# Pairs of rounded score matmuls on two row groups in the last part of an LSTM-and-attention kernel

## The chip, the cores and the metric

The kernel runs on one core of one Trainium2 chip. The metric is the device time of one execution in microseconds (us). The engines are TensorE (PE in the profile; its weight loads are PEld), VectorE (DVE), ScalarE (ACT), GpSimd (POOL) and the queue of SyncE (SP). Scores accumulate in PSUM, which the kernel divides into eight banks of 128 rows by 512 numbers.

## The reference, cut to what matters

A residual LSTM is followed by a residual attention with 16 heads of 16 features; an image key and value stand ahead of the 1024 words.

```python
x = x + lstm(x, cond, Wx, Wh, b)                  # 2 sequences, 1024 steps, 256 features
q, k, v = split_heads(x @ c_attn_w + c_attn_b)
k, v = concat([k_img, k]), concat([v_img, v])
scores = einsum('bhqd,bhkd->bhqk', q, k) / sqrt(16)
scores = where(kj <= qi + 1, scores, -10000.0) + mask
x = x + softmax(scores) @ v @ c_proj_w + c_proj_b
```

## The kernel before

The sequence is cut into eight phases of 128 steps (BLOCK). While the LSTM runs through one phase, the attention of the block of 128 queries before it is worked in, in eight bodies, one for each tile; a tile is four heads of one sequence, and each head has 32 partitions (LANES) of the operands. The LSTM's own steps form the long first stretch, which the change leaves as it is. What it touches is the last part: the attention of the eighth block, after the last LSTM step, in nine turns, `last_body(i, m, front)`. Turn i finishes tile i and begins tile m = i + 1. The first turn (i = -1) finishes the last tile of the block before and begins tile 0; the seven turns after it are alike; the ninth only finishes.

A softmax needs the maximum of each row ahead of the exponentials. For this the scores are made twice: once rounded (operands of type fp32r), only for the maximum, and once exactly, transposed, with the maximum as a further feature. The rounded scores of a tile are eight units u: `half = u // 4` says which 512 keys, `j = u % 4` which head. One unit is one matmul of 32 by 128 weights with 512 columns (`rounded_scores`, L344), on the row group of its head, that is on 32 of the 128 rows of the array. Where it holds the last block of keys (half 1), a causal mask is added by a matmul with the identity over the full array (L347). DVE takes the row maximum of each unit (`maxima`, L1031). Units alternate between two banks, `gp[0]` and `gp[1]`, so unit u waits on the maximum of unit u - 2 (semaphore `last_max`). The order on each engine is written out by hand:

- PE in a turn like the second: k and q projected (L582, L583), the sum of exponentials of the tile before (L612), the first four blocks of exact scores of tile i (L358), the reciprocals spread (L597), units 0 and 1, the output product (L603), an image product (L683), units 2 and 3, matmuls whose results nobody reads (`warm`, L608), the other exact scores (L358, L364), the next image product (L615), unit 4, the values of the tile's own block (`own_values`, L620 and L621), unit 5, the image value (`image_value`, L625), the first half of the probabilities times values (`values`, L386), units 6 and 7, the second half of L386, and the transpose of the maxima (`maxima_to_rows`, L630), which waits on DVE's last reduction (L1063).
- PE in the first turn has the same pieces in another order, with 14 `warm` matmuls between them.
- ACT copies k and q out (L803 to L811), takes the exponentials of the score banks `S[0]` to `S[3]` (L798), and copies the own values (L815).

`last_max` and `last_scores` count units. A matmul on fp32 operands shows as two matmuls in the trace; fp32r and bf16 ones show as one.

Of the kernel before, what the change touches and what calls it, by code (L numbers as in the profile page):

```python
# [28 lines left out]
AX = mybir.AxisListType.X  # L29
# [5 lines left out]
QUADS = 4  # L35
LANES = 32
# [3 lines left out]
BLOCK = P  # L40
PHASES = SEQ // BLOCK
# [3 lines left out]
CHUNK = 4  # L45
# [14 lines left out]
def lstm_attention(nc, x_t, wx, wh, b_x, h0, w_qk, b_qk, w_v, b_v, w_p, b_p, w_uk, b_uk, w_uv, b_uv,  # L60
                   mask, ident_in, pick_in, sel_in, tri_in, tri_t_in, head_col, out):
    ctx = ExitStack()
    with ctx:
# [24 lines left out]
        identh = sb("identh", [P, P], BF16)  # L88
# [142 lines left out]

        BEFORE = BODIES * (PHASES - 1)
        LATE = BODIES * (PHASES - 1 - CHUNK)

        def last_bodies(body):

# [61 lines left out]
        def _(pe):  # L298
# [41 lines left out]
            def rounded_scores(bank, tile, j, c, nb, total):  # L340

                last = mm(bank[:, 0:nb * BLOCK], q_r[quad(j), :], k_r[quad(j), tile, c * BLOCK:(c + nb) * BLOCK],  # L344
                          start=True, stop=c + nb < total, skip_group_check=True, tile_position=(LANES * j, 0))
                if c + nb == total:
                    last = mm(bank[:, (nb - 1) * BLOCK:nb * BLOCK], identh[:, :], tri_h[:, :], start=False, stop=True,  # L347
                              skip_group_check=True)
                return last
# [224 lines left out]
            def last_body(i, m, front):  # L574
# [8 lines left out]
                    mm(bank[:, 0:BLOCK], Bqk[:, m % TILES, which, :], ones_mask[:, m // TILES, block_keys],  # L583
                       start=False, stop=True).then_inc(ready, 1)

                def for_max(*units):

                    for u in units:
                        half, j = divmod(u, QUADS)
                        if u >= 2:  # L590
                            pe.wait_ge(last_max, 2 * QUADS * m + u - 1)
                        rounded_scores(gp[u % 2], m, j, half * CHUNK, CHUNK, PHASES).then_inc(last_scores, 1)

                def spread_reciprocals_of(count):
                    pe.wait_ge(rec_made, count)
# [9 lines left out]
                def warm(bank, count):  # L605

                    for _ in range(count):
                        mm(bank[:, 0:BLOCK], ident[:, :], tri[:, :], start=True, stop=True, skip_group_check=True)  # L608
# [23 lines left out]
                if not back:  # L632

                    pe.wait_ge(exp_done[0], QUADS * BEFORE)
                    scores_t(tile, range(CHUNK + 2, total), total)
                    for b in range(KT):
                        pe.wait_ge(ifg_done[b], SEQ)
                    pe.wait_ge(o_done, SEQ)
                    pe.wait_ge(misc_free, misc_use(PHASES - 1, BODIES - 1, 1, 1, "img2") + 1)
                    pe.wait_ge(x1_evac, 2 * BODIES * PHASES)  # L640
                    project(1, gp[1], k_proj)
                    project(0, gp[0], q_proj)
                    for b in range(BATCH):
                        for k in range(KT):
                            lo = b * D + k * P
                            last = nc.tensor.transpose(misc[:, lo:lo + P], X[:, k, b, :], ident[:, :])
                    last.then_inc(rows_proj, 1)
                    warm(gp_o, 2)
                    pe.wait_ge(qk_taken, 1)
                    for_max(0, 1)  # L650
                    warm(gp_o, 3)
                    for_max(2)
                    pe.wait_ge(rows_taken, 1)
                    image_scores_of_next()
                    warm(gp_o, 2)
                    for_max(3)
                    own_values()
                    for_max(4)
                    pe.wait_ge(exp_done[1], QUADS * LATE)
                    image_value()  # L660
                    values(tile, gp_o, range(CHUNK), total)
                    for_max(5)
                    values(tile, gp_o, range(CHUNK, total), total).then_inc(pv_sums, 1)
                    for_max(6)
                    warm(S[0], 3)
                    for_max(7)
                    warm(S[0], 4)
                    maxima_to_rows()
                    return
# [8 lines left out]
                spread_reciprocals_of(i + 1)  # L678
                if front:
                    pe.wait_ge(qk_taken, m + 1)  # L680
                    for_max(0, 1)
                output_product(i - 1, i + 1)
                mm(misc[0:QUADS, 0:BLOCK], KIMG[:, tile, :], q_max[:, :], start=True, stop=True).then_inc(img_scores, 1)  # L683
                if front:
                    for_max(2, 3)
                pe.wait_ge(out_added, i + 1)
                warm(gp_o, 2)
                pe.wait_ge(exp_done[0], QUADS * (BEFORE + i + 1))
# [2 lines left out]
                if front:  # L691
                    image_scores_of_next()
                    for_max(4)
                    own_values()
                    for_max(5)
                image_value()
                values(tile, gp_o, range(CHUNK), total)
                if front:
                    for_max(6, 7)
                pe.wait_ge(exp_done[1], QUADS * (LATE + i + 1))  # L700
                values(tile, gp_o, range(CHUNK, total), total).then_inc(pv_sums, 1)
                if front:
# [9 lines left out]
        def _(act):  # L712
# [77 lines left out]
            def last_body(i, m, front):  # L790
                back = i >= 0
                total = PHASES if back else PHASES - 1

                def exp(c, j):

                    nb = min(CHUNK, total - c * CHUNK)
                    act.wait_ge(p2_ready[c], QUADS * ((LATE if c else BEFORE) + i) + j + 1)
                    nc.scalar.activation(PT[:, j, c * CHUNK:c * CHUNK + nb, :].rearrange("p k q -> p (k q)"),  # L798
                                         S[j][:, 0:nb * BLOCK], ACT.Exp).then_inc(exp_done[c], 1)

                def take_k():
                    act.wait_ge(k_proj, m + 1)
                    nc.scalar.activation(k_r[:, m, SEQ - BLOCK:], gp[1][:, 0:BLOCK], ACT.Copy)  # L803
                    nc.scalar.activation(kv_all[:, m, SEQ - BLOCK:SEQ], gp[1][:, 0:BLOCK], ACT.Copy)

                def take_q():
                    act.wait_ge(q_proj, m + 1)
                    if back:
                        act.wait_ge(q_made, i + 1)
                    nc.scalar.activation(q_r[:, :], gp[0][:, 0:BLOCK], ACT.Copy, scale=SCALE)  # L810
                    nc.scalar.activation(qT[:, :], gp[0][:, 0:BLOCK], ACT.Copy, scale=SCALE).then_inc(qk_taken, 1)  # L811

                def take_v():
                    act.wait_ge(v_proj, m + 1)
                    nc.scalar.activation(kv_all[:, m, SEQ + (PHASES - 1) * P:], misc[:, 0:P], ACT.Copy).then_inc(v_taken, 1)  # L815

                if back:
                    if front:
                        take_k()
                        take_q()  # L820
                    for j in range(QUADS):
                        exp(0, j)
                    act.wait_ge(img_scores, i + 1)
                    nc.scalar.activation(PTi[:, :], misc[0:QUADS, 0:BLOCK], ACT.Exp).then_inc(img_exp, 1)
                    for j in range(QUADS - 1):
                        exp(1, j)
                    if front:
                        take_v()
                    exp(1, QUADS - 1)
                else:  # L830
                    exp(1, 0)
                    exp(1, 1)
                    take_k()
                    take_q()
                    exp(1, 2)
                    exp(1, 3)
                    take_v()
                act.wait_ge(pv_sums, i + 2)
                nc.scalar.activation(oT[:, :], gp_o[:, 0:BLOCK], ACT.Copy).then_inc(pv_taken, 1)
# [4 lines left out]
        def _(dve):  # L844
# [167 lines left out]
            def last_body(i, m, front):  # L1012
# [13 lines left out]
                def maxima(*units):  # L1026

                    for u in units:
                        half, j = divmod(u, QUADS)
                        dve.wait_ge(last_scores, 2 * QUADS * m + u + 1)  # L1030
                        v.reduce_max(mx[:, j, 1 + half:2 + half], gp[u % 2][:, :], AX).then_inc(last_max, 1)  # L1031

                def invert(count):
                    dve.wait_ge(den_cols, count)
# [16 lines left out]
                                    bp[:, :].unsqueeze(1).to_broadcast([P, BATCH, D]), ALU.add).then_inc(rows_taken, 1)  # L1051
                    maxima(0, 1)
                if front:
                    maxima(2)
                    if back:
                        maxima(3)
                    image_maxima()
                    if not back:
                        maxima(3)
                    maxima(4, 5, 6, 7)  # L1060
                    dve.wait_ge(last_max, 2 * QUADS * (m + 1))
                    dve.wait_ge(img_taken, m + 1)
                    v.tensor_reduce(MT[:, MAX_ROW::LANES], mx[:, :, :], AX, ALU.max, negate=True).then_inc(mt_done, 1)  # L1063
                    dve.wait_ge(max_rows, m + 1)
                    v.tensor_tensor(q_max[:, :], qT[:, :], misc[:, 0:BLOCK], ALU.add).then_inc(q_made, 1)
                else:
                    invert(i + 2)
                    normalise(i + 2)
                    add_output(i, i + 2)
# [77 lines left out]
```

## Time and profile before

| what | value |
| --- | --- |
| median of three runs | 2342.37 us |
| lowest and highest of the three | 2335.79 and 2344.51 us |
| the profiled execution, its own time | 2342.9 us |
| its span from first to last instruction | 2341.1 us |
| PE busy | 2049.7 us, 88% of the span |
| DVE busy | 1650.5 us, 70% |
| ACT busy | 1016.3 us, 43% |
| mean granted clock of TensorE | 0.992 of full speed |

The time of an execution is the span and 1.8 us around it. Shares over the whole span mix the LSTM's stretch, where PE, ACT and DVE wait on each other at each step, and the last part, which begins near 2215 us of the span and has other limits. The last part therefore is read by itself, in order of time.

### The profile page before, as it was taken

The page shows a single profiled execution, that of the slowest core. Times are in us where ns is not written, and L with a number is a line of the kernel's source. Part 1 is how long each engine was busy: PE and PEld are TensorE (multiplying, and loading weights), DVE is VectorE, ACT ScalarE, POOL GpSimd, SP SyncE. Part 2 cuts the span into 40 slices and gives each one's busy share as a digit, 9 for nine tenths or more (in the row PEclk, how much of TensorE's full clock was granted, in tenths as well). Part 3 has the DMA queues.
Part 4 walks back from the last instruction along what each step waited for, and adds up shares of the span by engine and source line. Part 5 has one row for each costly group of instructions (what it writes and reads, how often), then busy time and mean ns, then how long its engine had stood idle before and what let it go on. Part 6 is the DMA issues. An engine that isn't in the chain of part 4 may idle for free.

```text
span 2341.1 us, 139159 instructions
## 1 busy us (share of the span) xinstructions
PE 2049.7 (88%) x59580; PEld 1601.7 (68%) x59580; DVE 1650.5 (70%) x14495; ACT 1016.3 (43%) x4931; POOL 2.0 (0%) x5
## 2 busy tenths in 40 slices
PE   6888798888888888988998888888888888889899
PEld 4555576777777777776777776667667667667666
DVE  5777656767677777777777777777777777777743
ACT  2333334444444444444444444444444444544433
POOL 0000000000000000000000000000000000000000
PEclk9999889999999999999999999999999999999999
DMA  4010100000000000000000000000000000000000
GB/s 171 31 49 31 39 3 13 4 4 13 9 13 4 13 8 4 13 4 13 8 13 4 4 13 8 13 4 13 8 4 13 4 13 8 4 4 4 4 6 6
DMA packets 10106, 35.04 MB, mean 15 GB/s; under 512 B 1414, under 2 KB 4358, under 8 KB 9099
## 3 DMA queue, kind: packets, MB, share of 16 engines
q1 hardware_dynamic: 9484, 26.13, 3.1%
q8 instruction: 466, 7.63, 1.4%
q14 instruction: 156, 1.28, 0.2%
HBM read 16.16 MB, written 9.96 MB: 11 GB/s over the span
## 4 chain that ended last, share of the span: by engine, by line
PE 61%; DVE 29%; ACT 6%; issue 4%; DMA 0%; SPq 0%; DVEq 0%
PE gates_ps L306 32%; DVE gates_t L910 12%; ACT tanh_oc L744 6%; DVE state L912 5%; DVE h_ring L918 5%; DVE products L900 4%; PE gates_o_ps L315 4%; PE scores_ps L358 4%; PE misc_ps L491 3%; PE scores_ps L344 2%; PE misc_ps L492 2%; DVE mx L888 2%; PE misc_ps L507 2%; PE misc_ps L508 1%; PE scores_ps L347 1%
## 5 line engine op out<-in xcount | busy, mean ns | idle before, releaser
L306 PE MATMUL gates_ps<-Wh,h_ring 128*2 128x96 f32 (+1 forms) x32768 | 880.9, 248 | 271.7 <-DVE h_ring L918 264.9
L306 PEld LDWEIGHTS gates_ps<-Wh,h_ring 128*2 128x2 f32 (+1 forms) x32768 | 649.1, 97 | 464.5 <-DVE h_ring L918 422.8
L736 ACT ACTIVATE state<-gates_t 128x6 f32<-128x6 f32 x2048 | 388.1, 214 | 1034.9 <-DVE gates_t L910 1034.1
L910 DVE STREAM_TRANSPOSE gates_t<-gates_ps 128x96 f32<-128x96 f32 x2048 | 460.1, 263 | 481.7 <-PE gates_ps L306 478.5
L744 ACT ACTIVATE tanh_oc<-state 128x4 f32<-128x4 f32 x2048 | 383.0, 207 | 162.1 <-DVE state L900 161.6
L900 DVE CUSTOM_DVE_ANT_1 products<-state 128x4 f32<-128x4 f32 x4096 | 424.4, 160 | 0.0
L315 PE MATMUL gates_o_ps<-Wh,h_ring 128*2 128x64 f32 (+3 forms) x16384 | 418.5, 220 | 0.0
L918 DVE SCALAR_TENSOR_TENSOR h_ring<-tanh_oc 128x2 f32<-128x2 f32 x2048 | 329.3, 161 | 114.6
L900 DVE DVE_READ_ACCUMULATOR2_ANT state<- 128x1 f32 x4096 | 338.2, 83 | 0.0
L315 PEld LDWEIGHTS gates_o_ps<-Wh,h_ring 128*2 128x2 f32 (+3 forms) x16384 | 321.3, 98 | 0.0
L912 DVE STREAM_TRANSPOSE state<-gates_o_ps 128x64 f32<-128x64 f32 x1024 | 253.3, 247 | 1.1
L888 DVE TENSOR_REDUCE mx<-scores_ps 128x1 f32<-128x512 f32 (+3 forms) x320 | 161.7, 524 | 0.3 <-PE scores_ps L347 0.3
L727 ACT ACTIVATE PT<-scores_ps 128x512 f32<-128x512 f32 (+3 forms) x316 | 143.3, 453 | 1.2
L440 PE MATMUL scores_ps<-tri,ident 128*128 128x128 f32 x608 | 143.1, 317 | 0.0
L440 PEld LDWEIGHTS scores_ps<-tri,ident 128*128 128x128 f32 x608 | 95.9, 193 | 34.0 <-issue 13.5
L344 PE MATMUL scores_ps<-k_rounded,q_rounded 32*128 32x512 f32 (+3 forms) x320 | 115.4, 426 | 0.0
L358 PE MATMUL scores_ps<-q_max,kv_all 32*128 32x128 f32 x2304 | 104.4, 295 | 0.0
L358 PEld LDWEIGHTS scores_ps<-q_max,kv_all 32*128 32x128 f32 x2304 | 77.1, 185 | 16.8 <-issue 5.3
L479 PE MATMUL scores_ps<-kv_all,xT 128*128 128x256 f32 x240 | 83.9, 431 | 0.0
L491 PE MATMUL misc_ps<-x,Wqk 128*128 128x128 f32 x448 | 79.7, 300 | 0.0
L386 PE MATMUL misc_ps<-PT,kv_all 128*32 128x128 f32 x1736 | 69.3, 277 | 0.0
L491 PEld LDWEIGHTS misc_ps<-x,Wqk 128*128 128x128 f32 x448 | 58.4, 190 | 12.6
(133 smaller groups left out, 1400.7 us busy)
## 6 DMA issues: line engine op xcount, KB each, us to landing
gate_inputs<-PT SPq DMA_DIRECT2D x15, 512.0 KB, 3.5
xp_st<-gate_inputs SPq DMA_DIRECT2D x15, 512.0 KB, 4.0
out<-out_rows SPq DMA_DIRECT2D x16, 128.0 KB, 1.8
xT<-x_t SPq DMA_DIRECT2D x1, 1664.0 KB
kv_all<-wx SPq DMA_DIRECT2D x1, 1024.0 KB, 4.9
Wh<-wh SPq DMA_DIRECT2D x1, 1024.0 KB, 9.7
Wqk<-w_qk SPq DMA_DIRECT2D x1, 1024.0 KB
kv_all<-b_x SPq DMA_DIRECT2D x1, 512.0 KB, 6.8
```

Source lines behind the costliest of these rows:

```text
L306: last = mm(gp[b][LANES * j:LANES * j + BATCH * (st + 1), 0:IFG], lhsT, rhs[:, at:at + IFG], start=start, stop=stop, skip_group_check=True ...
L315: last = mm(o, lhsT, gates[:, j, :, IFG:HALF], start=start, stop=stop, skip_group_check=True, tile_position=(first_row, LANES * j))
L358: last = mm(S[j][:, at], kv_all[quad(j), tile, kb * BLOCK:(kb + 1) * BLOCK], q_max[quad(j), :], start=True, stop=kb != total - 1, skip_gro ...
L440: mm(bank[:, P:2 * P], ident[:, :], tri[:, :], start=True, stop=True, skip_group_check=True)
L491: mm(misc[:, 0:BLOCK], Wqk[:, n % TILES, which, k, :], X1[cur][:, k, n // TILES, :], start=k == 0, stop=False)
L736: nc.scalar.activation(gates[:, b, :, 0:O_AT].rearrange("p r g -> p g r"), Tsb[b][:, :].rearrange("p (g r) -> p g r", g=O_AT)[:, :, BATCH ...
L744: nc.scalar.activation(TOC[b][:, :, :], oc[:, :, b, BATCH * st:BATCH * (st + 1)], ACT.Tanh).then_inc(tc_done[b], 1)
L888: return v.reduce_max(mx[:, j, at:at + 1], S[j][:, 0:min(CHUNK, B - c) * BLOCK], AX)
L900: last = v.tensor_tensor_reduce(out=products[b][:, r, :].rearrange("p (a k) -> p a k", a=2), in0=state[:, now, at:at + 8].rearrange("p (a ...
L910: v.transpose(Tsb[b][:, :], gp[b][:, 0:IFG]).then_inc(ifg_done[b], 1)
L912: v.transpose(state[:, nxt, OUTS_AT:CELL_AT], gp_o[:, 0:KT * LANES]).then_inc(o_done, 1)
L918: v.scalar_tensor_tensor(h, TOC[b][:, 0, :], 1.0, TOC[b][:, 1, :], ALU.add, ALU.mult).then_inc(h_done[b], 1)
```

## The change

Rounded scores are issued two heads at a time by `for_max(u)`: the matmuls of units u and u + 1 stand next to each other, and their two masks, where they have one, follow behind both. In the second to the eighth turn unit 5 moves ahead of `own_values`, next to unit 4, and units 6 and 7 move from behind the first half of `values` to ahead of it, right behind `image_value`. Units 0 to 3 keep their places and waits. In the first turn units 2 to 5 use the four score banks, and 6 and 7 use `gp` again. There PE issues units 0 to 5 in a row, once all exponentials of the tile before have been read; `own_values` moves behind units 6 and 7, and the 14 `warm` matmuls become 8. ACT takes the four exponentials of the first turn ahead of k and q, DVE the maxima 0 to 3 ahead of the image's.

```diff
+        def max_bank(m, u):
+            banks = [*gp, *S, *gp] if m == 0 else gp * QUADS
+            return banks[u]
...
-                def for_max(*units):
-
-                    for u in units:
-                        half, j = divmod(u, QUADS)
-                        if u >= 2:
-                            pe.wait_ge(last_max, 2 * QUADS * m + u - 1)
-                        rounded_scores(gp[u % 2], m, j, half * CHUNK, CHUNK, PHASES).then_inc(last_scores, 1)
+                def for_max(u):
+
+                    half = u // QUADS
+                    for i in (u, u + 1):
+                        if m and i >= 2:
+                            pe.wait_ge(last_max, 2 * QUADS * m + i - 1)
+                        elif not m and i >= 6:
+                            pe.wait_ge(last_max, i - 5)
+                        j = i % QUADS
+                        last = mm(max_bank(m, i)[:, :], q_r[quad(j), :], k_r[quad(j), m, half * CHUNK * BLOCK:(half + 1) * CHUNK * BLOCK],
+                                  start=True, stop=not half, skip_group_check=True, tile_position=(LANES * j, 0))
+                        if not half:
+                            last.then_inc(last_scores, 1)
+                    if half:
+                        for i in (u, u + 1):
+                            mm(max_bank(m, i)[:, (CHUNK - 1) * BLOCK:], identh[:, :], tri_h[:, :], start=False, stop=True,
+                               skip_group_check=True).then_inc(last_scores, 1)
...
-                    warm(gp_o, 2)
+                    warm(gp_o, 4)
                     pe.wait_ge(qk_taken, 1)
-                    for_max(0, 1)
-                    warm(gp_o, 3)
+                    for_max(0)
+                    pe.wait_ge(exp_done[1], QUADS * LATE)
                     for_max(2)
+                    for_max(4)
                     pe.wait_ge(rows_taken, 1)
                     image_scores_of_next()
-                    warm(gp_o, 2)
-                    for_max(3)
-                    own_values()
-                    for_max(4)
-                    pe.wait_ge(exp_done[1], QUADS * LATE)
                     image_value()
                     values(tile, gp_o, range(CHUNK), total)
-                    for_max(5)
+                    for_max(6)
+                    own_values()
                     values(tile, gp_o, range(CHUNK, total), total).then_inc(pv_sums, 1)
-                    for_max(6)
-                    warm(S[0], 3)
-                    for_max(7)
+                    pe.wait_ge(last_max, 3)
                     warm(S[0], 4)
                     maxima_to_rows()
                     return
...
                     for_max(4)
                     own_values()
-                    for_max(5)
                 image_value()
+                if front:
+                    for_max(6)
                 values(tile, gp_o, range(CHUNK), total)
-                if front:
-                    for_max(6, 7)
                 pe.wait_ge(exp_done[1], QUADS * (LATE + i + 1))
                 values(tile, gp_o, range(CHUNK, total), total).then_inc(pv_sums, 1)
...
-                    exp(1, 0)
-                    exp(1, 1)
+                    for j in range(QUADS):
+                        exp(1, j)
                     take_k()
                     take_q()
-                    exp(1, 2)
-                    exp(1, 3)
                     take_v()
...
-                        v.reduce_max(mx[:, j, 1 + half:2 + half], gp[u % 2][:, :], AX).then_inc(last_max, 1)
+                        v.reduce_max(mx[:, j, 1 + half:2 + half], max_bank(m, u)[:, :], AX).then_inc(last_max, 1)
...
-                    maxima(2)
-                    if back:
-                        maxima(3)
+                    maxima(2, 3)
                     image_maxima()
-                    if not back:
-                        maxima(3)
                     maxima(4, 5, 6, 7)
```

## Rows read from the trace of the kernel before

**Rows 1.** The page: the shares of the chain that ended last, by engine.
```profile
PE 61%; DVE 29%; ACT 6%; issue 4%; DMA 0%; SPq 0%; DVEq 0%
```

**Rows 2.** Stretch table, the second turn: stretch, length, each engine's busy us, granted clock, DMA.
```profile
2230.00:2244.00 14.00, 13.93 (x188) 9.64 (x186) 6.58 (x14) 5.69 (x15) 0.00 (x0) 1.00 0.06 21
```

**Rows 3.** The chain in order of time, last part: start us, us, what.
```profile
2242.90 0.30 PE misc_ps L630
...
2271.48 0.41 PE gates_ps L583 x2
...
2278.77 0.33 PE scores_ps L364 x4
...
2326.36 0.30 PE misc_ps L630
```

**Rows 4.** Timeline, fifth turn, units 0 to 3: start, us, engine, line, operation [idle before].
```profile
2274.65 0.50 PE L344 MATMUL gates_ps<-k_rounded,q_rounded 32*128 32x512 f32 x2
...
2275.18 1.29 DVE L1031 TENSOR_REDUCE mx<-gates_ps 128x1 f32<-128x512 f32 x2
...
2276.52 0.18 PEld L344 LDWEIGHTS gates_ps<-k_rounded,q_rounded 32*128 32x128 f32 x1 [0.28 <-DVE mx L1031]
...
2277.59 1.17 PE L358 MATMUL scores_ps<-q_max,kv_all 32*128 32x128 f32 x32
```

**Rows 5.** Timeline, fifth turn, units 4 to 7 and what lies between.
```profile
2279.20 0.50 PE L344 MATMUL gates_ps<-k_rounded,q_rounded 32*128 32x512 f32 x1
...
2279.63 0.23 PE L347 MATMUL gates_ps<-tri_h,identh 128*128 128x128 bf16 x1
...
2279.69 0.66 PE L620 MATMUL misc_ps<-Wv,x 128*128 128x128 f32 x4
2279.89 0.69 DVE L1031 TENSOR_REDUCE mx<-gates_ps 128x1 f32<-128x512 f32 x1 [0.42 <-PE gates_ps L347]
...
2280.29 0.37 PE L621 MATMUL misc_ps<-Bv,ones_mask 1*128 1x128 f32 x1
...
2280.29 0.50 PE L344 MATMUL gates_ps<-k_rounded,q_rounded 32*128 32x512 f32 x1
...
2280.89 0.48 PE L625 MATMUL gates_o_ps<-PTi,VIMG 4*128 4x128 f32 x2
...
2281.30 1.08 PE L386 MATMUL gates_o_ps<-PT,kv_all 128*32 128x128 f32 x32
...
2282.31 0.50 PE L344 MATMUL gates_ps<-k_rounded,q_rounded 32*128 32x512 f32 x1
...
2283.48 1.08 PE L386 MATMUL gates_o_ps<-PT,kv_all 128*32 128x128 f32 x32
2284.33 0.17 DVE L1063 TENSOR_REDUCE MT<-mx 128x4 f32<-128x12 f32 x1
...
2284.65 0.30 PE L630 MATMUL misc_ps<-ident,MT 128*128 128x128 f32 x1
```

**Rows 6.** Timeline, first turn.
```profile
2216.71 0.28 ACT L803 ACTIVATE k_rounded<-gates_ps 128x128 fp32r<-128x128 f32 x1 [0.67 <-PE gates_ps L583]
...
2218.09 0.88 ACT L798 ACTIVATE PT<-scores_ps 128x384 f32<-128x384 f32 x2
2218.15 0.61 PE L608 MATMUL gates_o_ps<-tri,ident 128*128 128x128 f32 x4
...
2218.69 0.50 PE L344 MATMUL gates_ps<-k_rounded,q_rounded 32*128 32x512 f32 x2
...
2225.16 0.86 PE L386 MATMUL gates_o_ps<-PT,kv_all 128*32 128x128 f32 x24
...
2228.99 0.30 PE L630 MATMUL misc_ps<-ident,MT 128*128 128x128 f32 x1
```

**Rows 7.** Stretch table, where the granted clock falls and comes back (columns as in rows 2).
```profile
272.00:276.00 4.00, 2.17 (x96) 1.83 (x96) 2.48 (x25) 1.49 (x8) 0.00 (x0) 1.00 0.22 83
...
304.00:308.00 4.00, 3.78 (x88) 3.10 (x92) 2.38 (x26) 1.66 (x9) 0.00 (x0) 0.77 0.00 0
```

## Prediction: what the change should do to the time

> **What bounds the kernel now.** I read the page first: PE is busiest (88%, in the table above), and the chain that ended last lies on PE for 61% and on DVE for 29% of the span [rows 1]. That is mostly the LSTM, which the change leaves alone. So I went to the stretch it edits. In the stretch table of the second turn the reader is to see PE busy for 13.93 of 14 us while DVE has 6.58 and ACT 5.69 [rows 2]: the last part runs at PE's pace. The chain in order of time says the same, as it hardly leaves PE, and it gives the length of a turn: from the transpose at 2242.90 to that at 2326.36 there are six turns, 83.46 us, 13.91 each [rows 3]. The third view is the timeline of one turn, to see which score units already run beside each other. What counts on PE is from one start to the next, as the busy time of a matmul includes a tail that the next one covers: a unit of 0.50 us is followed after 0.43.
>
> **Units 0 to 3 in the seven like turns: nothing.** Units 0 and 1 already stand together: two matmuls in 0.50 us, as long as one [rows 4]. So two row groups do run side by side, and a pair costs one unit. Units 2 and 3 are already neighbours too, with the same waits as afterwards, and unit 3 comes late because its bank is read out: its weight load begins at 2276.52, 0.05 us after the maximum of unit 1 ends (2275.18 + 1.29) [rows 4]. That stays. A maximum takes half of 1.29, 0.645 us.
>
> **Units 4 and 5: nothing.** Let T be the start of unit 4 (2279.20 in the fifth turn). Before, it takes 0.43 to its mask, 0.06 from there to L620, 0.60 for L620; then unit 5 starts with L621 at the very same time, 2280.29, since they use different row groups; the image value starts at 2280.89 = T + 1.69 [rows 5]. Unit 5 thus already has a partner. Afterwards: the pair 0.43, two masks 0.06 each (four masks in a row take 0.33 [rows 3], the one alone that is followed by another tiling 1.17/2 - 0.43 = 0.16 [rows 5], so a further one costs (0.33 - 0.16)/3 = 0.06), L620 at T + 0.55, L621 at T + 1.15. L621 now has nobody beside it; a bias product followed by the full array costs 0.41 [rows 3], and without that change of tiling I take 0.21 to 0.41. The image value starts at T + 1.36 to T + 1.56.
>
> **Units 6 and 7: 0.65 us a turn.** Before, from the image value (2280.89): 0.41 for it, 1.01 for the first values, 1.17 for two units with a mask each (2282.31 to 2283.48), 1.17 for the second values with their end, and L630 at 2284.65: T + 5.45 [rows 5]. Afterwards units 6 and 7 stand right behind the image value, and unit 7 waits for its bank, that is for the maximum of unit 5. The first maximum starts 0.69 after its matmul (2279.89 against 2279.20 [rows 5]), so the two end at T + 0.69 + 2 x 0.645 = T + 1.98, and unit 7 starts 0.05 later, at T + 2.03. PE is there at T + 1.77 to T + 1.97 at the latest, with the image value done, so the wait decides and which end of the range for L621 is right doesn't matter. Queued behind that wait on PE are the masks of both units and all of values; behind these wait ACT's copy of the sums and DVE's last maxima. Then 0.43 for unit 7, 0.06 and 0.16 for the masks: values start at T + 2.68. Twice 1.01 and some 0.1 to L630 give T + 4.80. The gain is 5.45 - 4.80 = 0.65.
>
> What is late next? DVE: its last two maxima start 0.26 after the first mask, T + 2.72, end at T + 4.01, and the reduction L1063 with 0.32 to L630 (2284.33 to 2284.65 [rows 5]) allows L630 at T + 4.33, 0.47 ahead of PE. PE sets the end of the turn again. Over seven turns: 7 x 0.65 = 4.55 us.
>
> One rule speaks against expecting more. The rows show 0.43 for a pair and 1.29 for its two maxima [rows 4, 5]. The Trainium skill, TensorEngine Tiling (Array Packing), section Performance Considerations (PSUM Bottleneck), says that tiling quickens the matmuls and not the reading of their results, which may then be the bound. Here that is the wait of unit 7; the sum with it is 4.55, without it that of the first rival below.
>
> **The first turn: 3.3 us.** Before, 10.84 us lie between the first warm matmul (2218.15) and L630 (2228.99) [rows 6]. Afterwards, from start to start: eight warm passes, twice the 0.54 of four, 1.08; units 0 to 3 between 0.43 (all four row groups at once) and 0.86 (two pairs); units 4 and 5 with masks 0.55; L615 0.21 (an estimate from half of a 0.41 product of two passes); image value 0.41; first values 1.01; units 6 and 7 with masks 0.55; own values 0.60 + 0.41; values of three blocks 0.79 (24 of the 32 matmuls, 0.86 busy [rows 6]); eight warm passes again, 1.08. For units 0 to 3 the trace has no fp32r row with four groups; its nearest is the exact scores, 32 matmuls over the four groups in 1.10 from start to start, 0.034 each against the 0.15 of one full matmul of L620 [rows 4, 5], so four do run at once and I lean to 0.5. The sum is 7.12 to 7.55, with 0.1 to L630: L630 at 2225.4 to 2225.8.
>
> DVE is close behind: its first maximum starts 0.53 after the pair (2275.18 against 2274.65 [rows 4]), at 2219.23 + 0.53; eight of 0.645, the copy of the image's scores (0.17, as its nearest row L1063), and 0.32 to L630 end at 2225.4. So the two ends meet, a second bound under the first. I take 2225.7: 3.3 us earlier; bounds 3.2 and 3.6. The wait for the exponentials costs nothing: ACT sits idle for 0.67 us ahead of L803 [rows 6], and the two exponentials that move there take 0.88 [rows 6], so k is copied 0.2 later, while q, which releases the units, comes out of a second product, four matmuls of 0.15 and a bias of 0.41 behind k's, 1.0 us later. If that cover were gone the units would start 0.9 later and the gain of this turn would be 2.4. own_values waits for the image's scores to be copied, at 2222.5, and PE gets to it at 2222.4 to 2222.8: at most 0.1. No DMA is moved; the stores on SP only start earlier.
>
> **The sum.** 4.55 + 3.3 = 7.9 us. Against the profiled execution, 2342.9 - 7.9 = 2335.0 us, 0.34%. The median of the runs shown is 0.5 us below that execution, so it makes no other case. What a measurement of this kernel can tell from no change is about 0.5%, 11.7 us, so the likeliest outcome is within it, on the fast side.
>
> **Rivals.**
> - *The maxima don't hold up unit 7.* Then the pair runs beside the image value, as unit 5 does beside L621 [rows 5], from T + 1.36 instead of T + 2.03: 0.67 more a turn, 4.7 in all, 2330.3 us. For it: PE has nothing else there. Against: the 1.29 of two maxima was the same wherever I looked, and their bank is the same. Chance 0.10.
> - *The change doesn't do what it says: the pairs of half 1 run one after the other.* Then unit 5 starts at T + 0.43 and ends at T + 0.86, the masks, own_values and the image value take until T + 2.40 (0.12 + 0.60 + 0.41 + 0.41), units 6 and 7 add 0.86 and 0.22, values and the rest 2.12, and L630 comes at T + 5.60: 0.15 later than before, 1.0 over seven turns. The first turn would keep 3.3 less twice 0.43, 2.4. Together 2342.9 + 1.0 - 2.4 = 2341.5 us. Against it stand units 0 and 1 and unit 5 beside L621 [rows 4, 5]; only the different half could speak for it. Chance 0.07.
> - *The clock falls: slower.* The first turn loses six warm matmuls, and each like turn gains up to 0.45 us in which PE waits for a maximum. Early in the span PE was busy for 2.17 of 4 us, and after that the granted clock went from 1.00 to half, 1.2 GHz instead of 2.4, and was back only in the stretch from 304 us, some 28 us later [rows 7]. A turn is nearly all PE, so 28 us at half the clock lose about 14 us: 2335 + 14 = 2349 us. It decides if PE idles about as much in a turn as there; in the forecast it idles for less than 0.6 of 13.3 us. Chance 0.05. The Trainium skill, TensorE: Matmul & The Clock Gate, Part 1, tells of the same two rates, the lower as the default which activity lifts; the rows of the early stretch agree with it.
>
> **How the numbers follow.** The forecast, 2335.0, has 0.78. The range starts from the lowest run less the gain, 2335.8 - 7.9 = 2327.9, which takes in the first rival, and goes to 2341, which leaves out serial pairs and a fallen clock, 0.12 together: 2328 to 2341. Faster by over 0.5% (below 2330.7 against the median) needs the first rival or a low run by itself: 0.12. Slower by over 0.5% (above 2354) needs a clock that stays low for longer than in [rows 7]: 0.02. The rest, 0.86, lies within.
>
> **What would show it.** In the profile after: L630 to L630 in 13.26 us instead of 13.91; units 4 and 5 as two matmuls in about 0.50 with two masks behind; unit 7's weight load with idle time before it that DVE's mx ended, some 0.05 behind the second maximum; values 2.68 behind unit 4; the first turn's L630 near 2225.7; a granted clock of 1.00 throughout the part. Wrong would be: a length per turn of 12.6 (the first rival), two units 0.43 apart (the second), a clock below 1.00 from 2216 on (the third), or a gain in the first turn outside 3.2 to 3.6.

## The result, and the profile after

The changed kernel takes 2334.75 us (median of 20 runs, 2328.91 to 2338.39), the kernel before 2342.41 us in 20 runs beside them: a ratio of 0.9966, 95% interval 0.9958 to 0.9975, or 7.7 us (5.9 to 9.8). The forecast was 2335.0.

The profiled execution took 2329.77 us, with a span of 2328.0 us. The span differs from that of before by 13.1 us, but 3.9 of these lie ahead of anything that was changed: the first projection of the last part starts at 2211.66 instead of 2215.57. In the thirteen profiles of this study, all with the same instructions up to that point, its start lies between 2203.7 and 2215.6. The profile of before has three short falls of the granted clock in the LSTM's stretch (0.58 in 865 to 869 us, 0.59 in 934 to 938, 0.63 in 1892 to 1896) and that of after has none; no run shows that this is the whole of the 3.9. The last part alone varies far less, so it is measured by itself from here on. "First turn" is from the start of k's projection to the start of the transpose of the maxima (L630 before, L646 after), "like turn" from one such transpose to the next, "end" from the last one to the end of the span; all are taken from the unrounded trace.

| | first turn | like turn (mean of 7) | end | last part |
| --- | --- | --- | --- | --- |
| before | 13.42 | 13.91 | 14.76 | 125.55 |
| after | 9.55 | 13.06 | 15.36 | 116.32 |
| gain | 3.87 | 7 x 0.850 = 5.95 | -0.60 | 9.2 |
| predicted | 3.3 | 7 x 0.65 = 4.55 | 0 | 7.9 |

The last part gains 9.2 us in the profiles, within the interval of the timed runs.

First the timeline of the fifth turn after, the same that [rows 4] and [rows 5] show of before (start, us, engine, line, operation [idle before and who ended it]). The lines have moved: L601 is a unit, L607 its mask, L636 and L637 the own values, L641 the image value, L392 the values, L1039 the maxima.

```profile
2268.85 0.50 PE L601 MATMUL gates_ps<-k_rounded,q_rounded 32*128 32x512 f32 x2
...
2269.28 0.28 PE L607 MATMUL gates_ps<-tri_h,identh 128*128 128x128 bf16 x2
...
2269.40 0.66 PE L636 MATMUL misc_ps<-Wv,x 128*128 128x128 f32 x4
2269.55 1.29 DVE L1039 TENSOR_REDUCE mx<-gates_ps 128x1 f32<-128x512 f32 x2 [0.42 <-PE gates_ps L607]
...
2270.29 0.50 PE L601 MATMUL gates_ps<-k_rounded,q_rounded 32*128 32x512 f32 x1
2270.32 0.38 PE L641 MATMUL gates_o_ps<-PTi,VIMG 4*128 4x128 f32 x2
...
2270.89 0.18 PEld L601 LDWEIGHTS gates_ps<-k_rounded,q_rounded 32*128 32x128 f32 x1 [0.38 <-DVE mx L1039]
2270.89 0.49 PE L601 MATMUL gates_ps<-k_rounded,q_rounded 32*128 32x512 f32 x1
...
2271.53 1.95 PE L392 MATMUL gates_o_ps<-PT,kv_all 128*32 128x128 f32 x64
2271.58 1.29 DVE L1039 TENSOR_REDUCE mx<-gates_ps 128x1 f32<-128x512 f32 x2 [0.74 <-PE gates_ps L607]
2272.90 0.17 DVE L1067 TENSOR_REDUCE MT<-mx 128x4 f32<-128x12 f32 x1
2273.41 0.14 PEld L646 LDWEIGHTS misc_ps<-ident,MT 128*128 128x128 f32 x1 [0.20 <-issue]
```

With T = 2268.85: units 4 and 5 run as two in 0.50; unit 6 runs beside the image value at T + 1.44; unit 7, issued next to it, starts 0.60 later, at T + 2.04, when the maximum of unit 5 has ended. So of the two pairs that the change makes in a like turn, only 4 and 5 run together. The values start at T + 2.68 and run through as 64 matmuls, and the transpose comes at T + 4.56 instead of T + 5.45.

The chain in order of time shows the same from the other side. In the chain of before a like turn was PE from end to end; now DVE stands in it once a turn, seven times in all:

```profile
2230.35 1.30 DVE mx L1039 x2
2231.65 0.04 issue
2231.70 0.49 PE gates_ps L601
2232.19 0.22 PE gates_ps L607 x2
2232.41 1.89 PE gates_o_ps L392 x64
2234.29 0.26 PE misc_ps L646
```

The first turn after, in the timeline, answers to [rows 6]:

```profile
2214.24 1.06 PE L624 MATMUL gates_o_ps<-tri,ident 128*128 128x128 f32 x8
...
2215.22 0.50 PE L601 MATMUL gates_ps<-k_rounded,q_rounded 32*128 32x512 f32 x2
...
2215.23 0.72 PE L601 MATMUL scores_ps<-k_rounded,q_rounded 32*128 32x512 f32 x4
2215.76 1.29 DVE L1039 TENSOR_REDUCE mx<-gates_ps 128x1 f32<-128x512 f32 x2 [0.62 <-PE scores_ps L601]
...
2215.89 0.28 PE L607 MATMUL scores_ps<-tri_h,identh 128*128 128x128 bf16 x2
...
2216.01 0.34 PE L631 MATMUL misc_ps<-KIMG,qT 128*128 128x4 f32 x2
...
2216.96 1.28 DVE L1039 TENSOR_REDUCE mx<-scores_ps 128x1 f32<-128x512 f32 x2
...
2219.42 1.28 DVE L1039 TENSOR_REDUCE mx<-gates_ps 128x1 f32<-128x512 f32 x2
...
2220.22 1.16 PE L624 MATMUL scores_ps<-tri,ident 128*128 128x128 f32 x8
...
2220.74 0.17 DVE L1067 TENSOR_REDUCE MT<-mx 128x4 f32<-128x12 f32 x1
...
2221.21 0.27 PE L646 MATMUL misc_ps<-ident,MT 128*128 128x128 f32 x1
```

All six units are through 0.79 us after the first has started, masks included (2215.22 to 2216.01). DVE then takes maxima, with the copy of the image's scores between them, without a pause until 2220.70. By the 0.32 from its last reduction to the transpose, as in [rows 5], DVE would allow the transpose at about 2221.06; PE, behind its last warm matmuls, starts it at 2221.21, 0.15 later. The two engines thus end this turn nearly together.

Not all of this gain comes from units that run side by side. The turn also has six warm matmuls less, 12 passes, an estimate of 1.6 us at the 0.54 for four passes of [rows 6]. With two alternating banks some of them stood where a unit had to wait for a maximum anyway, so the pairs, the free banks and the missing warm matmuls can't be told apart here, and no run separates them.

The loss at the end is the clock. Stretch table of the last microseconds (stretch, length, busy us of PE, PEld, DVE, ACT, POOL, granted clock, DMA):

```profile
2322.00:2324.00 2.00, 1.15 (x11) 0.80 (x12) 0.47 (x2) 0.11 (x1) 0.00 (x0) 0.93 0.00 0
2324.00:2326.00 2.00, 0.85 (x2) 0.14 (x1) 0.42 (x1) 0.00 (x0) 0.00 (x0) 0.50 0.00 0
```

The granted clock falls to half, 1.2 GHz, as the last output product runs, which takes 1.20 us instead of 0.70. Before, the fall came only behind that product. The change doesn't reach this place; it only moves it in time. The other 0.1 of the loss begins with the first product of the ninth turn (L612 before), which follows the last transpose by 0.47 instead of 0.32, of which 0.05 is regained behind it: ACT's copy of the sums, which the product needs, is less hidden once the values end next to the transpose.

### The profile page after: what moved, and what is told of

Read it like the earlier page. It is cut to its first block, busy times and chain, and to the rows that moved or that the text cites. A ratio compares the mean times of both kernels' runs of the same rounds, so it can differ in the third digit from the quotient of the medians.

```text
span 2328.0 us, 139135 instructions
## 1 busy us (share of the span) xinstructions
PE 2035.9 (87%) x59568; PEld 1594.1 (68%) x59568; DVE 1647.8 (71%) x14495; ACT 1014.0 (44%) x4931; POOL 2.0 (0%) x5
## 4 chain that ended last, share of the span: by engine, by line
PE 60%; DVE 30%; ACT 6%; issue 4%; DMA 0%; SPq 0%; DVEq 0%
PE gates_ps L312 32%; DVE gates_t L918 12%; ACT tanh_oc L754 6%; DVE state L920 5%; DVE h_ring L926 5%; DVE products L908 5%; PE gates_o_ps L321 4%; PE scores_ps L364 4%; PE misc_ps L497 3%; PE scores_ps L350 2%; PE misc_ps L498 2%; DVE mx L896 2%; PE misc_ps L513 2%; PE misc_ps L514 1%; PE scores_ps L353 1%
## 5 line engine op out<-in xcount | busy, mean ns | idle before, releaser
L392 PE MATMUL misc_ps<-PT,kv_all 128*32 128x128 f32 x1736 | 69.3, 277 | 0.0
```

## The experiments

All are single profiles of the last part unless a ratio is given; edits are against the changed kernel if not said otherwise.

**The two halves of the change apart.** One kernel has the changed first turn and in the like turns the order of before, with a helper `unit(u)` that waits, then issues one unit and its mask:

```diff
-                    for_max(4)
+                    unit(4)
                     own_values()
+                    unit(5)
                 image_value()
-                if front:
-                    for_max(6)
                 values(tile, gp_o, range(CHUNK), total)
+                if front:
+                    unit(6)
+                    unit(7)
```

> Only the first turn is changed; the seven like turns keep the old order of units 4 to 7. If the gain of the first turn stands by itself: from the start of k's projection to the first turn's transpose of the maxima 9.55 us as in the changed kernel (13.42 before), the like turns 13.91 us each, the whole last part (from k's projection to the end of the span) 125.5 - 3.9 = 121.7 us. If instead the first turn owes some of its gain to the like turns, or hands it back to them (a later start, a lower clock), the second turn is longer than 13.91 or the part is above 122.5.

The other is the kernel before with its own first turn, and in the like turns pairs in the new places; `pair(u)` issues two units and then their two masks. Its edit is against the kernel before:

```diff
-                    for_max(4)
+                    pair(4)
                     own_values()
-                    for_max(5)
                 image_value()
+                if front:
+                    pair(6)
                 values(tile, gp_o, range(CHUNK), total)
-                if front:
-                    for_max(6, 7)
```

> Only the seven like turns are changed; the first turn is that of before. If the gain per turn is its own: 13.06 us per turn as in the changed kernel, the first turn 13.42 us, the last part 125.5 - 7 x 0.85 = 119.6 us (0.5 more if the clock falls at the very end as it did in the changed kernel's profile). If the turns profit from the banks or order of the first turn: more than 13.2 per turn.

Measured: the first turn alone has 9.55 us and 13.90 per like turn, last part 121.6; the like turns alone have 13.44 for the first and 13.06 each, last part 119.7. By themselves they gain 3.9 and 5.8 us, 9.7 in all, against 9.2 together. The missing 0.5 is the clock at the last output product, which, of these three kernels, fell that early only in the one with both. Turn by turn the two halves add up, and neither lends the other anything.

**Is it the pair, or its place?** Units 6 and 7 stay a pair but go back between the halves of the values.

```diff
                 image_value()
+                values(tile, gp_o, range(CHUNK), total)
                 if front:
                     for_max(6)
-                values(tile, gp_o, range(CHUNK), total)
```

> The changed kernel with the pair of units 6 and 7 moved back between the two halves of the values. Theory A (the pair pays by its early place: DVE gets its last maxima early and the values run unbroken): PE reaches the pair near T + 2.8 (T is the start of unit 4), both start at once, the last two maxima end near T + 4.8, and DVE sets the transpose at T + 5.1: turns of 13.5 to 13.7 us, last part near 120. Theory B (two heads on two row groups are the gain, wherever they stand; here unit 7 even has no wait for DVE): turns of 13.06 us or shorter, last part 116 or less.

A like turn takes 13.60 us. The timeline of the fourth like turn:

```profile
2262.05 0.50 PE L601 MATMUL gates_ps<-k_rounded,q_rounded 32*128 32x512 f32 x2
...
2262.75 1.29 DVE L1039 TENSOR_REDUCE mx<-gates_ps 128x1 f32<-128x512 f32 x2 [1.51 <-PE gates_ps L607]
2264.07 0.17 DVE L1067 TENSOR_REDUCE MT<-mx 128x4 f32<-128x12 f32 x1
...
2264.39 0.30 PE L646 MATMUL misc_ps<-ident,MT 128*128 128x128 f32 x1 [0.61 <-DVE MT L1067]
```

Here both run together (two in 0.50), and still the turn is 0.54 longer: DVE has sat idle for 1.51 us ahead of its last two maxima, and PE then waits 0.61 for them. In the changed kernel it isn't running side by side that pays in units 6 and 7, as there they don't; standing early is. Of the 0.85 a turn, 0.31 remain here.

**Units 4 and 5 back in their old places**, unit 5 beside the bias product of the own values.

```diff
-                    for_max(4)
+                    unit(4)
                     own_values()
+                    unit(5)
                 image_value()
```

> The changed kernel with units 4 and 5 of the like turns back in their old places (unit 5 beside the bias product L621 of the own values), units 6 and 7 as a pair ahead of the values. If joining units 4 and 5 is worth nothing, as the prediction's step had it: 13.06 us a turn. If it pays by bringing DVE's maxima of both forward, since unit 7 waits for the second of them: unit 5's maximum ends near T + 2.42 instead of T + 1.98, unit 7 starts near T + 2.47 instead of T + 2.04, and a turn takes 13.4 to 13.5 us.

Six of the seven like turns take 13.56 us, 0.50 longer. So either move taken back costs 0.50 to 0.54 of the 0.85, and with one move alone 0.31 or 0.35 is left: together they gain more than the two by themselves. The timeline of the fourth turn shows why:

```profile
2257.27 0.50 PE L350 MATMUL gates_ps<-k_rounded,q_rounded 32*128 32x512 f32 x1
...
2258.36 0.49 PE L350 MATMUL gates_ps<-k_rounded,q_rounded 32*128 32x512 f32 x1
...
2259.05 0.69 DVE L1046 TENSOR_REDUCE mx<-gates_ps 128x1 f32<-128x512 f32 x1 [0.40 <-PE gates_ps L353]
...
2259.80 0.50 PE L601 MATMUL gates_ps<-k_rounded,q_rounded 32*128 32x512 f32 x1 [0.35 <-DVE mx L1046]
```

On PE unit 5 is as well covered at T + 1.09 as at T. But its maximum starts at T + 1.78, and not right behind that of unit 4, and unit 7 waits for it until T + 2.53. Joining 4 and 5 pays because unit 7, once it stands early, waits for the maximum of unit 5.

**Do row groups run side by side, and what is in the 0.43 of a unit?** Unit 5 is put on unit 4's rows.

```diff
-                        j = i % QUADS
+                        j = 0 if m and i == 5 else i % QUADS
```

> In the like turns unit 5 is computed from head 0's rows instead of head 1's, on the row group of unit 4 (its maximum is then that of another head); all else as in the changed kernel. If two row groups run side by side and one group takes its two units one behind the other: the pair's masks come some 0.21 later (half of the 0.43 from a unit to what follows, as six units in a row took 0.67 in the first turn), unit 7 starts at T + 2.25 instead of T + 2.04, and a turn takes 13.27 us instead of 13.06. If the 0.43 of a unit is all streaming: 0.43 more, 13.5 us. If the pairing gains only by the masks that stand together: 13.06 us.

Six of the seven turns take 13.29 us, 0.23 more, close to the first theory. The timeline of the fourth turn:

```profile
2259.57 0.73 PE L601 MATMUL gates_ps<-k_rounded,q_rounded 32*128 32x512 f32 x2
...
2260.22 0.28 PE L607 MATMUL gates_ps<-tri_h,identh 128*128 128x128 bf16 x2
```

Two units on one row group take 0.73 instead of 0.50: a second unit behind the first costs 0.23 by itself. So row groups do run beside each other, and of the 0.43 from a unit to its mask some 0.2 are not the unit's columns but are paid once, before a full-array matmul can start. It isn't the mask's bank that costs them. In the first turn of before, the warm matmuls behind units 0 and 1 write to another bank and also start 0.43 after them (2218.69 in [rows 6]):

```profile
2219.12 0.94 PE L608 MATMUL gates_o_ps<-tri,ident 128*128 128x128 f32 x6
```

The type of the operands changes at both places too, and no run separates it from the tiling. The Trainium skill, TensorEngine Tiling (Array Packing), Key Properties, says that a change of the tiling mode drains the engine. The trace agrees, with 0.43 against 0.23.

**Unit 7 without its wait.** Units 6 and 7 of the like turns go to score banks that ACT has read.

```diff
-            banks = [*gp, *S, *gp] if m == 0 else gp * QUADS
+            banks = [*gp, *S, *gp] if m == 0 else [*gp, *gp, *gp, S[0], S[1]]
...
-                        if m and i >= 2:
+                        if m and i >= 6:
+                            pe.wait_ge(exp_done[1], QUADS * (LATE + m - 1) + i - 5)
+                        elif m and i >= 2:
```

> In the like turns units 6 and 7 go to the first two score banks, which ACT has read by then, so that unit 7 no longer waits for the maximum of unit 5. If that wait sets the pace: units 6 and 7 start together near T + 1.4, the values near T + 2.1, the transpose at T + 4.0, a turn of 12.5 us instead of 13.06, 3.9 us over seven turns (the first rival of the prediction, which put it at 0.67 a turn). If something else is just behind (DVE, which must still take four maxima in a row, or ACT's exponentials): 12.8 to 13.06.

A like turn takes 12.37 us, 0.68 less than after. The timeline of the fourth turn:

```profile
2258.28 0.37 PE L639 MATMUL misc_ps<-Bv,ones_mask 1*128 1x128 f32 x1
...
2258.29 0.50 PE L603 MATMUL scores_ps<-k_rounded,q_rounded 32*128 32x512 f32 x2
...
2258.60 0.38 PE L643 MATMUL gates_o_ps<-PTi,VIMG 4*128 4x128 f32 x2
...
2259.13 1.96 PE L392 MATMUL gates_o_ps<-PT,kv_all 128*32 128x128 f32 x64
2259.18 1.29 DVE L1041 TENSOR_REDUCE mx<-scores_ps 128x1 f32<-128x512 f32 x2
2260.51 0.17 DVE L1069 TENSOR_REDUCE MT<-mx 128x4 f32<-128x12 f32 x1
2261.01 0.14 PEld L648 LDWEIGHTS misc_ps<-ident,MT 128*128 128x128 f32 x1 [0.20 <-issue]
```

Both units now run beside the last bias product and the image value, and the values start at T + 2.00 (T is 2257.13 here). The wait for unit 5's maximum was the bound of the changed turn, and the whole 0.68 between T + 2.68 and T + 2.00 comes out at the turn's end. DVE is near: by 0.32 behind its last reduction it would allow the transpose at 2260.83, 0.18 ahead of PE.

**The warm matmuls.** First without those of the like turns, then without those ahead of the first units.

```diff
-                warm(gp_o, 2)
+                if not front:
+                    warm(gp_o, 2)
                 pe.wait_ge(exp_done[0], QUADS * (BEFORE + i + 1))
```

> The changed kernel without the two warm matmuls (four passes, 0.64 us) of each like turn; the wait ahead of them stays. If they stand on the path: 0.6 less per turn, 12.45 us, last part 4.3 us shorter. If they fill a wait (for ACT's exponentials, which end 0.5 us ahead of the scores' start in the profile, or for DVE's maxima of units 2 and 3, which end 1.2 us ahead of unit 4): 12.9 to 13.06. If they keep the clock up: a granted clock under 1.00 in the like turns and longer turns.

```diff
-                    warm(gp_o, 4)
                     pe.wait_ge(qk_taken, 1)
```

> The changed kernel without the four warm matmuls (eight passes, 1.09 us) ahead of units 0 and 1 of the first turn. Units then start when ACT has copied q, 0.9 us earlier, and with them DVE's eight maxima, which end the turn together with PE: first turn 8.7 us from k's projection to its transpose instead of 9.55, last part 0.9 us shorter. If DVE and PE had slack against each other: less. If the pause of some 0.2 us costs the clock: a granted clock under 1.00 in the first or second turn, and no gain or a loss.

Without those of the like turns a turn takes 12.32 us, 0.74 less, and the granted clock stays at 1.00 through all seven: these matmuls were plainly on the path. They had taken 0.64; the exact scores behind them now start as DVE has added the output's rows, 0.10 sooner behind unit 3 than the warm matmuls did. Without those of the first turn that turn takes 8.83 us, 0.72 less and not 0.9: the units start 0.87 earlier, but DVE is then still adding the rows of the output (L1057) and begins its first maximum 0.69 behind them instead of 0.54. In this run the clock fell in the sixth like turn, which took 14.60 us; the others took 13.01 to 13.14.

**All three together.**

> The three edits together: units 6 and 7 in the score banks, no warm matmuls in the like turns, none ahead of units 0 and 1. If they add up: turns of 11.9 us, last part 116.3 - 3.9 - 4.3 - 0.9 = 107.2 us, and the time 0.7% to 0.8% below the kernel before. If DVE becomes the bound of the turns once PE has lost its idle time and its warm matmuls: turns of 12.2 to 12.6 us. If PE idles more and the clock falls: turns far longer in places, with a granted clock of half.

2318.29 us (median of 5) against 2340.18 (9 runs) of the kernel before: a ratio of 0.9913, interval 0.9900 to 0.9927. A like turn takes 11.64 us, just what the single edits promise (13.06 - 0.68 - 0.74); first turn 8.83. This version beats the kernel before, and by its last part, 105.2 us against 116.3, the changed one too.

**The changed kernel twice more**, for its turns and its clock.

> The changed kernel itself once more, for its last part and its clock. If the last part is as fixed as it looks: first turn 9.55 us, like turns 13.06 us, 116 to 116.5 us in all, whatever the LSTM's stretch takes this time. If the granted clock falls in a like turn now and then, as it did for one turn in the runs with one row group and without the first warm matmuls: one turn 1.5 us longer, with a granted clock under 1.00 behind the wait of unit 7.

> The changed kernel a third time, with the same expectations: 13.06 us in each like turn if the clock holds, one turn of 14.6 us if it falls behind the wait of unit 7.

13.06 us per like turn in both and 1.00 throughout them; the end took 15.24 and 15.39.

**The clock in a like turn.** It fell in three runs, in one turn each: with one row group (the seventh of the like turns, 14.86 us), without the first warm matmuls (the sixth, 14.60) and with unit 5 by the bias (the first, 15.10), some 1.5 us each. The stretch table of the second of them:

```profile
2294.00:2296.00 2.00, 2.00 (x32) 1.53 (x26) 0.58 (x2) 1.35 (x3) 0.00 (x0) 1.00 0.00 0
2296.00:2298.00 2.00, 1.90 (x21) 1.24 (x24) 1.25 (x3) 0.99 (x3) 0.00 (x0) 0.95 0.00 0
2298.00:2300.00 2.00, 2.00 (x48) 2.00 (x43) 1.08 (x3) 0.00 (x0) 0.00 (x0) 0.50 0.03 8
2300.00:2302.00 2.00, 2.00 (x27) 1.50 (x19) 0.29 (x1) 0.28 (x1) 0.00 (x0) 0.70 0.00 0
```

By the shares of the stretches the fall comes each time within 1 us behind the end of unit 7's wait, and the clock is back early in the next turn. In the eight profiles whose unit 7 waits early like this (the three of the changed kernel among them) it happened in 3 of 56 turns; in the five others (before, the first turn alone, the pair between the values, the two with free banks) in none of 35. That is too few to say that the wait causes it. The wait isn't needed for such a fall either, as the three short falls in the LSTM's stretch of before show; what sets it off stays open.

## Why the prediction was right, and where it was off

- *What bounds.* Right: the like turns ran at PE's pace, and each edit of PE's order moved them by about what it took from PE or from the wait.
- *Units 0 to 3: nothing.* Right. From the transpose to T, the part of a turn that holds them, the fifth turn takes 8.50 us after and 8.47 before.
- *Units 4 and 5: nothing.* Wrong as a statement on its own, and right on PE alone. The prediction counted PE's time for unit 5, which is as well hidden beside L621, and used the earlier maxima that the joined pair brings in the next term without crediting them to it. Put back, the pair costs 0.50 a turn.
- *Units 6 and 7: 0.65 a turn.* The mechanism was right to 0.01: unit 7 at T + 2.04 (2.03 predicted), held by the maximum of unit 5, and the values at T + 2.68 (2.68). The mis-sized term is "twice 1.01 and some 0.1" from there to the transpose, 2.12; it measured 1.88. The two halves of the values now follow each other unbroken, 0.94 each, where a half with another matmul behind it took 1.01, and the 0.1 to the transpose is gone. That is the whole 0.24 by which T + 4.80 became T + 4.56. Seven times that is 1.7; the like turns gained 1.4 more than forecast, as T itself comes 0.03 later in its turn.
- *What is late next.* DVE allowed the transpose at T + 4.37 by its own rows (2272.90 + 0.32), 4.33 in the prediction; PE was 0.19 behind it and not 0.47.
- *The first turn: 3.3, bounds 3.2 and 3.6.* It gained 3.87, beyond the bounds. Half of the 0.57 is a choice without a reason: with its lean of 0.5 for units 0 to 3 PE's sum gives 2225.4, as DVE's does, and the prediction took 2225.7. The other half is terms. The largest is the units 0 to 5 with masks, 0.98 at least, which measured 0.79: units 4 and 5 were counted as a pair behind the first four with a full 0.43, but a further unit on row groups that still run costs only 0.23. Eight warm passes took 0.98 and not 1.08, twice, while the units 6 and 7 with masks took 0.66 and not 0.55. DVE's bound was also put too high, with 0.645 for each maximum; in a row without a pause two took 1.20 (2215.76 to 2216.96).
- *The end: nothing.* It lost 0.60, of which 0.5 is the clock at the last product and 0.1 the copy of the sums. No term stood for it.
- *The rivals.* The maxima did hold up unit 7; the run with free banks shows that this rival's price, 0.67 a turn, was right: 0.68. The rule of the Trainium skill that the prediction weighed (TensorEngine Tiling (Array Packing), PSUM Bottleneck) pointed at the right place, and the trace agrees: 0.50 for the pair, 1.29 for its maxima. Serial pairs: units 4 and 5 took 0.50 together, so it fell; its price was also too high, as a second unit on the same row group costs 0.23 and not 0.43. The clock: the changed kernel kept it through the like turns in all three profiles; where it fell in a turn of a relative, it cost 1.5 us and not 14, because it was back early in the next turn and not 28 us later.

The sum was 7.9, the last part gained 9.2 in the profiles: 0.57 and 1.4 too little in the first and the like turns, and 0.60 of loss at the end not seen. That the medians of the timed runs differ by 7.7, so near the forecast, is luck: their interval, 5.9 to 9.8, takes in both figures. The prediction also put what a measurement can tell from no change at 0.5%; 20 runs against 20 left an interval of 0.25% to 0.42%.

## What to carry to other kernels

Before counting what a matmul costs, look at what follows it: of the 0.43 us from a unit on 32 rows to a full-array matmul only some 0.23 were its own columns, so putting like ones together saves even where nothing runs side by side. Before moving work between places that both look covered on the busy engine, follow what it feeds: unit 5 was covered on PE in either place, and the turns were 0.50 us apart by the time at which DVE could take its maximum. A pair that shares two banks with the pair ahead of it runs together only if the reader has finished both; two banks that lay idle elsewhere were worth 0.68 us a turn, on top of the 0.85 of the reordering.

## What the runs showed of the hardware

- Six units of 512 columns on the four row groups ran in 0.67 us (2215.22 to 2215.89 for the masks' start), where one alone takes 0.43 to its mask.
- The granted clock fell in single turns in which PE shows busy for 1.90 of 2 us and the next stretch for 2.00, and near the end of the span its fall wanders against the work, between 0 and 0.5 us of cost from run to run.
- The start of the last part varied by 12 us (2203.7 to 2215.6) with the same instructions ahead of it, more than the change is worth. The profiles at both ends of that differ early: in the stretch to 300 us the mean granted clock was 0.98 in the one and 0.96 in the other. In the third profile of the changed kernel, which starts its last part at 2203.8, the clock was back at 1.00 from 300 us on; in the profile of before, at 2215.6, it stood at 0.50 until 304 us and 0.77 in the stretch behind.
